# A two-layer cross-attention and feed-forward block on one core: the second attention starts from half of the first batch's maxima

**Profile.** The page is one execution under the profiler, slowest core; times in us unless marked ns, Lnnn a source line. Parts: engine busy times, 40 slices in busy tenths (PEclk is TensorE's granted clock), DMA queues, the critical chain, the costliest instruction groups (busy, mean ns, idle before and its releaser), DMA issues.

```text
span 382.3 us, 7294 instructions
## 1 busy us (share of the span) xinstructions
PE 338.0 (88%) x2768; PEld 222.4 (58%) x2768; DVE 246.3 (64%) x448; ACT 170.3 (45%) x289; POOL 121.6 (32%) x148
## 2 busy tenths in 40 slices
PE   4789989899979977797999997989897996999967
PEld 3466556455558965463666665656456653765655
DVE  2889787874445376877444447377576579736964
ACT  3236656457630726424556664354362343244202
POOL 6601000010010004101665555284253454463210
PEclk9769999999989899969999999999898999999987
DMA  5991000020200000010000050000130003000200
GB/s 170 410 419 50 2 3 2 2 55 2 57 0 3 2 0 2 2 51 4 2 2 2 3 112 3 2 0 3 49 65 2 0 5 82 3 0 20 69 14 14
DMA packets 8320, 16.07 MB, mean 42 GB/s; under 512 B 1888, under 2 KB 6112, under 8 KB 7392
## 3 DMA queue, kind: packets, MB, share of 16 engines
q1 hardware_dynamic: 8288, 15.62, 12.5%
HBM read 14.97 MB, written 0.59 MB: 41 GB/s over the span
## 4 chain that ended last, share of the span: by engine, by line
PE 65%; DVE 25%; issue 5%; DMA 1%; ACT 1%; POOL 1%; SPq 0%; DVEq 0%; POOLq 0%
PE psum L570 63%; DVE nm L1323 4%; DVE neg_max L1410 4%; DVE r_ko L1451 3%; DVE rden L1437 3%; DVE rden L1344 1%; DVE xn L1190 1%; PE psum L592 1%; DVE r_q L1217 1%; DMA early_sb<-in_early 1%; DVE r_q L1221 1%; DVE r_q L1240 1%; DVE stats L1178 1%; DVE r_p L1393 1%; POOL rstd L1074 1%
## 5 line engine op out<-in xcount | busy, mean ns | idle before, releaser
L1410 DVE TENSOR_REDUCE neg_max<-psum 128x2 f32<-128x768 f32 x64 | 60.2, 955 | 47.2 <-PE psum L570 47.1
L1003 ACT ACTIVATE r_p<-psum 128x1536 f32<-128x1536 f32 x32 | 46.4, 1451 | 48.1 <-PE psum L570 48.1
L1148 POOL TENSOR_TENSOR late_sb<-r_p 128x512 f32<-128x512 f32 x31 | 40.4, 1303 | 79.9 <-ACT r_p L1003 75.4
L570 PE MATMUL psum<-r_p,r_v 128*32 128x256 f32 (+1 forms) x512 | 51.7, 391 | 3.1 <-DVE r_ko L1438 3.1
L570 PE MATMUL psum<-r_q,r_ko 64*128 64x256 f32 x384 | 46.8, 376 | 0.0
L1073 POOL TENSOR_SCALAR veps<-mv 128x2 f32<-128x2 f32 x16 | 5.2, 322 | 129.3 <-DVE mv L1181 129.2
L1323 DVE TENSOR_REDUCE nm<-psum 128x2 f32<-128x512 f32 x64 | 39.7, 684 | 3.9 <-PE psum L570 3.9
L1149 POOL TENSOR_TENSOR late_sb<-late_sb,r_p 128x512 f32<-128x512 f32 x31 | 40.4, 1302 | 2.4
L935 ACT ACTIVATE r_p<-psum 128x1024 f32<-128x1024 f32 x32 | 31.0, 1021 | 19.0 <-PE psum L570 19.0
L570 PEld LDWEIGHTS psum<-r_q,r_ko 64*128 64x128 f32 x384 | 34.1, 187 | 7.0
L570 PEld LDWEIGHTS psum<-r_p,r_v 128*32 128x32 f32 (+1 forms) x512 | 22.9, 123 | 25.6 <-issue 11.5
(11 more groups left out here) (144 smaller groups left out, 559.1 us busy)
## 6 DMA issues: line engine op xcount, KB each, us to landing
r_q<-in_tw SPq DMA_DIRECT2D x4, 1024.0 KB, 15.7
r_q<-inverse_rows SPq DMA_DIRECT2D x4, 512.0 KB, 5.5
late_sb<-in_late SPq DMA_DIRECT2D x1, 1484.0 KB, 10.0
r_ko<-in_mem_k SPq DMA_DIRECT2D x4, 256.0 KB, 3.7
rows_sb<-in_rows SPq DMA_DIRECT2D x1, 836.0 KB, 6.7
r_q<-inverse_rows SPq DMA_DIRECT2D x2, 384.0 KB, 4.5
r_w<-in_wv SPq DMA_DIRECT2D x1, 512.0 KB, 10.8
r_w<-in_wk SPq DMA_DIRECT2D x1, 512.0 KB, 15.6
```

Source lines behind the costliest of these rows:

```text
L570: return nc.tensor.matmul(o, w, m, start=start, stop=stop, skip_group_check=True)
L1003: nc.scalar.activation(p1[:, at:at + 2].rearrange("p n k s -> p n (k s)"), scores1, ACT.Exp, scale=float(DK1) ** -0.5).then_inc(sem("s1_re ...
L1148: then(nc.gpsimd.tensor_tensor(to, p1[:, n:n + 2, 0, :], p1[:, n:n + 2, 1, :], ALU.add))
L1410: signal(nc.vector.tensor_reduce(neg_max1[:, b % 2, qt, :, c], psum[:, o:o + 2, 0:keys], AX.X, ALU.max, negate=True), kind)
```

**Timings so far.**

| What | Value |
|---|---|
| median of three runs | 382.54 us (378.89 to 383.27) |
| profiled execution, own time | 384.43 us |
| profiled execution, span | 382.3 us |
| mean granted TensorE clock | 0.951 |
| busy TensorE | 338.0 us, 88% |
| busy VectorE | 246.3 us, 64% |
| busy ScalarE | 170.3 us, 45% |
| busy GpSimd | 121.6 us, 32% |
| chain that ended last | TensorE 65%, VectorE 25%, issue 5% |

**Reference program.**

```python
x = x + L0_xattn(layernorm(x), ctx, ctx)   # 16 heads of 8
x = x + L0_ffn(layernorm(x))               # weights merged per batch from 8 experts
x = x + L1_xattn(layernorm(x), ctx, ctx)   # 16 heads of 64, 256 + 128 memory keys
x = x + L1_ffn(layernorm(x))               # top-2 routing, 4 gated experts, causal convolution
...
# L0_ffn, for batch b: g[b] = mean_s(gate(x[b])) over 8 experts
mW1[b] = W1 + sum_e g[b, e] * TW1[e];  mW2[b] = W2 + sum_e g[b, e] * TW2[e]
out[b] = gelu(x[b] @ mW1[b].T + mb1[b]) @ mW2[b].T + mb2[b]
...
# L1_xattn
scores = q @ k.T / sqrt(64);  attn = softmax(scores);  out = attn @ v
```

**Modification.** Slot 0 is reached after the maxima of four pairs of batch 0 (eight maxima). Those of its other four pairs, and everything of batch 1, are taken in slots, two pairs in slots 0, 5, 7, 9 and 11 and one pair in the others, until the lead is nine pairs as before. The maxima of batches 0 and 1 are split and transposed in halves of four pairs (`splits`), so `t1` runs six times in place of four. The merged layer's first matmuls (`u1`) of all batches still come ahead of slot 0; its `cubic`, `tanh`, `gate` and `y1` for batches 2 and 3, `y1` of batch 1 as VectorE reads it, and the normalisations and transpositions of batches 1 to 3 are put beside slots 0 to 9. The waits in the engines' parts follow. Six query units come ahead of slot 0 in place of eleven. `mw2` and the first two `ff_y` buffers change their place in SBUF. While maxima are made, small units have the one spare bank 7. GpSimd does the later batches' inverse roots and bias sums between its key sums.

```diff
         for c in range(2):
             small("u1", (b, c), "a", wide)
+    pairs = H // 2
+    def maxima(n, qt):
+        b, c = divmod(n, pairs)
+        double("a1", (b, c, qt), "v", narrow1[:2])
     u1(0)
     small("m2", (0,), "v", wide)
     step("cubic", (0,))
-    u1(1)
+    small("m2", (1,), "v", wide)
     step("tanh", (0,), "a")
-    small("m2", (1,), "v", wide)
     small("m2", (2,), "v", wide)
     step("gate", (0,))
+    small("m2", (3,), "v", wide)
+    small("u1", (1, 0), "a", wide)
+    small("y1", (0,), "v", wide)
+    small("u1", (1, 1), "a", wide)
+    small("v1", (3, 1), "v", wide)
+    for c in range(4, 6):
+        small("k1", (1, c), "a", wide)
+    step("norm", (2, 0))
+    small("xt2", (0,), "a", wide)
     step("cubic", (1,))
-    small("m2", (3,), "v", wide)
+    late = (2, 3, 4, 5)
+    for c in range(2):
+        small("q1", (0, c), "a", late)
     step("tanh", (1,), "a")
-    small("v1", (3, 1), "v", wide)
-    small("y1", (0,), "v", wide)
-    step("gate", (1,))
-    u1(2)
-    step("norm", (2, 0))
-    small("y1", (1,), "v", wide)
-    step("cubic", (2,))
-    small("xt2", (0,), "a", wide)
-    small("q1", (0, 0), "a", wide)
-    step("norm", (2, 1))
-    small("q1", (0, 1), "a", wide)
-    step("tanh", (2,), "a")
-    beside = [
-        [("gate", (2,), ""), ("u1", (3, 0), "a")],
-        [("u1", (3, 1), "a"), ("y1", (2,), "v")],
-        [("cubic", (3,), ""), ("norm", (2, 2), "")],
-        [("tanh", (3,), "A"), ("xt2", (1,), "a")],
-        [("gate", (3,), ""), ("xt2", (2,), "a")],
-        [("y1", (3,), "v"), ("k1", (1, 4), "a")],
-        [("k1", (1, 5), "a"), ("norm", (2, 3), ""), ("k1", (1, 6), "a")],
-        [("xt2", (3,), "a"), ("k1", (1, 7), "a")],
-    ]
-    pairs = H // 2
-    for c in range(pairs):
-        for qt in range(TB):
-            double("a1", (0, c, qt), "v", wide)
-        place(beside[c], wide)
-        if c + 2 < pairs:
-            small("q1", (0, c + 2), "a", wide)
-    step("parts1", (0,))
-    for c in range(3):
-        small("q1", (1, c), "a", wide)
-    small("t1", (0,), "v", wide)
-    for qt in range(TB):
-        double("a1", (1, 0, qt), "v", wide)
+    small("u1", (2, 0), "a", late)
+    for c in range(4):
+        maxima(c, 0)
+        small("q1", (0, c + 2), "a", late)
+        maxima(c, 1)
+        if c < 3:
+            small("u1", ((2, 1), (3, 0), (3, 1))[c], "a", late)
+        if c == 0:
+            step("gate", (1,))
+    step("parts1", (0, 0))
+    units.append(("y1", (1,), (6,), ""))
+    units.append(("t1", (0, 0), (7,), "v"))
+    def lead(n):
+        return n + 5 + min(4, max(0, (n - 3) // 2)) if n >= 0 else 3
+    def query_lead(n):
+        return lead(n) + (1 if 0 <= n < 4 else 2)
+    merged_layer = {
+        0: [("y1_out", (1,), ""), ("cubic", (2,), "")],
+        1: [("norm", (2, 1), ""), ("xt2", (1,), "a"), ("tanh", (2,), "A")],
+        2: [("gate", (2,), ""), ("k1", (1, 6), "a")],
+        3: [("y1", (2,), "v"), ("k1", (1, 7), "a"), ("cubic", (3,), "")],
+        4: [("norm", (2, 2), ""), ("tanh", (3,), "A")],
+        5: [("xt2", (2,), "a"), ("gate", (3,), "")],
+        6: [("y1", (3,), "v")],
+        8: [("norm", (2, 3), "")],
+        9: [("xt2", (3,), "a")],
+    }
+    split_at = {3: (0, 1), pairs - 1: (1, 0), pairs + 2: (1, 1), 2 * pairs - 1: (2, 2), 3 * pairs - 1: (3, 2)}
     finishing = {}
...
     for n in range(B * pairs):
         b, hp = divmod(n, pairs)
-        nb, nc_ = divmod(n + pairs + 1, pairs)
-        spare = narrow1[::2] if nb >= B else narrow1[2:]
-        if hp == pairs - 1 and b + 1 < B:
-            step("parts1", (b + 1,))
-        if nb < B:
-            double("a1", (nb, nc_, 0), "v", narrow1[:2])
+        ahead = [m for m in range(lead(n - 1) + 1, lead(n) + 1) if m < B * pairs]
+        spare = narrow1[2:] if ahead else narrow1[::2]
+        if n in split_at:
+            step("parts1", split_at[n])
+        if ahead:
+            maxima(ahead[0], 0)
         if hp == pairs - 1 and b == 2:
             step("inverse1", (b,))
         units.append(("s1", (b, hp), (2, 3, 4, 5), "a"))
-        if nb < B:
-            double("a1", (nb, nc_, 1), "v", narrow1[:2])
-        if hp == pairs - 1 and b + 1 < B:
-            small("t1", (b + 1,), "v", spare)
+        if ahead:
+            maxima(ahead[0], 1)
+        if n in split_at:
+            small("t1", split_at[n], "v", spare)
+        if ahead[1:]:
+            maxima(ahead[1], 0)
+        place(merged_layer.get(n, []), spare)
         place(finishing.get(n, []), spare)
         if n:
             after(n - 1)
-        fb, fc = divmod(n + pairs + 3, pairs)
-        if fb < B:
-            small("qk" if fb > 1 else "q1", (fb, fc), "a", spare)
+        if ahead[1:]:
+            maxima(ahead[1], 1)
+        for m in range(query_lead(n - 1) + 1, query_lead(n) + 1):
+            if m < B * pairs:
+                fb, fc = divmod(m, pairs)
+                small("qk" if fb > 1 else "q1", (fb, fc), "a", spare)
     after(B * pairs - 1)
     step("pass", (B - 2,))
     small("w1", (B - 1,), "v", narrow1[::2])
...
         p0 = r_p[:, :].rearrange("p (n j k s) -> p n j k s", n=4, j=2, k=2)
         p1 = r_p[:, 0:4 * KT1 * S].rearrange("p (n k s) -> p n k s", n=4, k=KT1)
         mw1 = r_p[:, 0:B * F].rearrange("p (b f) -> p b f", b=B)
-        mw2 = r_p[:, B * F:2 * B * F].rearrange("p (c b h) -> p c b h", c=FC, b=B)
+        mw2 = r_q[:, 4096:4096 + B * F].rearrange("p (c b h) -> p c b h", c=FC, b=B)
         wq1_sb, wk1_sb, wv1_sb, wo1_sb = (r_w[:, i * 1024:(i + 1) * 1024] for i in range(4))
         pick_max = r_w[:, 4096:4096 + pairs * P // 2].bitcast(BF16).rearrange("p (c m) -> p c m", c=pairs)
         u0 = [r_o[:, i * 1024:(i + 1) * 1024] for i in range(2)]
...
             first, second = slice(0, S), slice(S, 2 * S)
             return (second, first) if in_group(b, c) else (first, second)
+        def halves(b, c):
+            return (b, c // 4 if b < 2 else 2)
+        def pairs_of(b, h):
+            return slice(4 * h, 4 * h + 4) if b < 2 else slice(0, pairs)
+        splits = [halves(b, c) for b in range(B) for c in range(0, pairs, 4 if b < 2 else pairs)]
         def nm_buffer(b, part):
             return 2 if (b, part) == (0, 1) else b % 2
...
                 return mm
             def s1(o, b, c):
-                if c == 0:
-                    pe.wait_ge(sem("t1_read_v"), b + 1)
+                part = splits.index(halves(b, c))
+                if c == pairs_of(*splits[part]).start:
+                    pe.wait_ge(sem("t1_read_v"), part + 1)
                     pe.wait_ge(sem("pick_max_ready"), 1)
                 rows_ = [slice(j * DK1, (j + 1) * DK1) for j in range(2)]
                 for j in range(2):
                     matmul(bank(o + 2 * j).rearrange("p (k s) -> p k s", k=2), pick_max[rows_[j], c, :],
-                           nmt1[rows_[j], b % 2, :].unsqueeze(1).to_broadcast([DK1, 2, S]), stop=False)
+                           nmt1[rows_[j], part % 2, :].unsqueeze(1).to_broadcast([DK1, 2, S]), stop=False)
                 for j in range(2):
-                    matmul(bank(o + 2 * j + 1, slice(0, S)), pick_max[rows_[j], c, :], nmt1[rows_[j], b % 2, :],
+                    matmul(bank(o + 2 * j + 1, slice(0, S)), pick_max[rows_[j], c, :], nmt1[rows_[j], part % 2, :],
                            stop=False)
                 for kt in range(KT1):
                     for j in range(2):
...
                 add_bias(1, b, "b2")
-            for b in range(B):
-                inverse_root(2, b)
+            def merged_bias(b):
                 pool.wait_ge(sem("xn_ready"), 2 * B + b + 1)
                 add_bias(2, b, "bo1")
+            inverse_root(2, 0)
+            merged_bias(0)
+            inverse_root(2, 1)
             def prepare_taps():
...
                     to = key_sum[:, pair % 2]
                     then(nc.gpsimd.tensor_tensor(to, p1[:, n:n + 2, 0, :], p1[:, n:n + 2, 1, :], ALU.add))
                     nc.gpsimd.tensor_tensor(to, to, p1[:, n:n + 2, 2, :], ALU.add).then_inc(sem("key_sum_ready"), 1)
+                    if pair in (0, 4, 8):
+                        merged_bias(1 + pair // 4)
+                    if pair in (3, 6):
+                        inverse_root(2, 2 if pair == 3 else 3)
                     if b and hp == (2 if b == B - 1 else 4):
                         inverse_root(3, b - 1)
                     if b and hp == (3 if b == B - 1 else 5):
```

More of the change, by code:

```diff
@@ L406, in xattn_ffn_kernel @@
         ff_u = [r_o[:, b * 1024:(b + 1) * 1024] for b in range(B)]
-        ff_y = [r_q[:, 4096 + b * 1024:4096 + (b + 1) * 1024] for b in range(B)]
+        ff_y = [(r_p if b < 2 else r_q)[:, at:at + 1024] for b, at in enumerate((2048, 3072, 6144, 7168))]
         sums1 = r_k[:, 6144:8192]
@@ L538, in _ @@
                         sem("mem_k_loaded"), 16)
-            sp.wait_ge(sem("y1_filled"), B)
+            sp.wait_ge(sem("y1_filled"), 2)
```

(37 more changed lines are left out.)

**Effect.** New time over old: 1.0495, so slower.

The change made the kernel slower. The median of four runs is 403.29 us (398.05 to 404.67) against 382.06 us before. Two of the four count as slow runs, with a lower granted clock, so the ratio, 1.0495 with a 95% interval of 1.0414 to 1.0576, is that of the fast runs. The profiled execution took 398.05 us, its span is 396.3 us and its mean granted clock 0.966. The spans of the two traces differ by 14.0 us and the medians by 21.2 us: the traces show where the 14 us go, and the rest is not broken down.

What follows compares the result with a forecast made beforehand. VectorE was taken to set the pace just before the second attention, TensorE inside it. At most 9.2 us won, less 2 and 3 us of TensorE waits, gave about -4 us: 378 us, range 370 to 384.

Steps and rivals of the forecast that it cites:

- 19 us of VectorE's work: Ahead of the first scores: ten maxima 9.5 us, four cubic and gate steps 4.8, three merged outputs perhaps 5, moved into slots.
- the early start is not the gain: First exponential from 179.6 to near 161 us; TensorE's share of moved work lands in full slots, none of it removed.
- the strongest way to a slower kernel: In ten slots TensorE waits a whole 1.2 us step each: 12 + 2 - 9.2 gives +5, 387 us; chance 0.08.
- I take 0.3 us for each slot, 3 us in all: In the ten fuller slots, maxima queued behind 1.2 us VectorE steps hold TensorE, adding 3 us.
- about 2 us: Ahead of slot 0, eight maxima still pace TensorE: its 4.8 us wait for twenty, times 8 / 20.
- the 3.4 us of slow clock: TensorE's loss from 160 to 170 us at granted clock 0.66, about 3.4 us, counted as winnable.
- the forecast's own sum: Whole kernel: -9.2 + 2 + 3, about -4 us.
- -9.2 us of idle time and slow clock: Before the second attention, at most 5.8 us TensorE idle time from 150 to 180 us plus 3.4 us slow clock.

**Why the prediction was wrong.**

The forecast was 378 us, within 370 to 384, about 4 us faster. The measured median is 403.29 us, 5% slower.

**Main cause.** In slots 0 to 12 TensorE stood idle 18.6 us, where it had stood idle 0.85 us, because the moved work has three PSUM banks there in place of six and TensorE, working in order, waits for each bank's reader. Of the 18.6 us, 9.0 are waits for a maximum that still reads the only pair, 5.5 for the only spare bank, 2.4 for queries made too late and 1.7 for a normalisation. The slots had the same three banks before, with two maxima each; the waits for a maximum come from slots that now take four. What too few banks can cost is shown by the kernel before itself: with its order untouched and the stretch ahead of slot 0 kept to those three banks it took 413.94 us, 31 us more. That the moved merged layer is not needed for the loss is shown by putting it back ahead of slot 0 (with small units spread over four banks there): 403.75 us, 5.3% slower than before, and still 13.65 us of idle time in the slots.

Right in number, and partly by luck: the first exponential was forecast near 161 us, as 19 us of VectorE's work leave, and came at 161.6. VectorE's busy time up to it did fall by 18.5 us, but VectorE no longer set the pace ahead of slot 0 (busy 10.3 of the last 18.7 us); TensorE's busy time up to it fell by 17.3 us, and its idle time by 0.7 us. That the early start is not the gain was right too; TensorE's work arrived in slots that were full of it, and its busy time grew by 17.5 us there.

Right in kind: the strongest way to a slower kernel was named as maxima on one pair of banks and small units on one spare bank. It was priced at 1.2 us for each of ten slots and given 8 chances in 100. The waits measured 18.6 us over twelve intervals, about 1.5 us each, mostly for the maxima's own reductions and the spare bank; a step of 1.2 us stood before a maximum only once.

Wrong, the step that failed: "I take 0.3 us for each slot, 3 us in all", for TensorE's waits in the fuller slots. The measured idle time is 18.6 us. The step was priced by VectorE's share (4.4 rising to over 6 us in each 10), and VectorE's share was near that (48.65 us of 90.31, 5.4 in 10). But a pair of banks is held for the whole 0.96 us reduction however idle VectorE is otherwise: two maxima with no matmuls between them cost TensorE 1.10 us, each of the five times that they stood so in the slots. Cutting four VectorE steps in the slots to an eighth of their columns brought nothing that can be told from the change (401.89 us).

Wrong: "about 2 us" of waits for the eight maxima ahead of slot 0. It took the rate of a stretch with three pairs of banks. The measured idle time is 6.1 us, half of it because the units' bank counter put nearly all single-bank units on one bank; with them spread over four banks the idle time was 3.05 us.

Wrong: the 3.4 us of slow clock counted as won. The granted clock was 0.76 and 0.90 from 160 to 180 us, so about as much was lost again, from the gaps of slot 0 on.

With these sizes the forecast's own sum closes, up to slot 12: -9.2 us of idle time and slow clock taken as won, + 6.1 ahead of slot 0, + 17.75 in the slots (18.6 - 0.85), + 3.4 of slow clock gives +18 us, and the exponential of slot 12 was 17.2 us late. TensorE was busy as long up to there as before (208.5 against 208.3 us), so the delay is idle time. The two traces end 14 us apart; the medians differ by 21 us, and where the rest lies is open. What stays open is how much of the 18.6 us a deeper ring in the slots would return: scores and values hold five banks there, and no run had more than three free. Another order of the same units in the slots took 2.7 us of idle time away and returned nothing that can be told from the change (ratio to before 1.0446, the change 1.0495).

**What to carry to other kernels.**

Before work is moved into a stretch, count the buffers that the stretch leaves free, not only the idle time of its engines: a unit that follows another on the same bank, with no other work between them, costs the in-order producer the time of the reader plus the handover (here 1.10 us for a reduction of 0.96 us). Moving work into the gaps of an engine that is not full does not help if the engine that is full has to wait for it. And where several kinds of units share one round-robin counter, list which bank each one gets: here all seven in one loop got the same one.

**What the runs showed of the hardware.**

A shortage of banks was paid twice, as gaps and as clock. In the kernel before with the stretch ahead of slot 0 kept to three banks, TensorE stood idle 20.2 us of 59.3, mostly in gaps of 0.5 to 2.4 us, and the granted clock was 0.57, near its lower level of 1.2 GHz. On six banks the same stretch had 5.8 us of idle time of 30.8 and a granted clock of 0.89. The edit changed nothing but banks, and it cost 14.4 us of idle time and 14.0 us of slower matmuls (39.0 us busy in place of 25.0).

Gaps alone do not settle the clock: ahead of slot 0 the changed kernel was idle 6.1 of 18.7 us, with gaps of 0.3 to 1.4 us, at a granted clock of 1.00, and the clock fell (0.76 from 160 to 170 us) after gaps of 1.10, 1.10 and 2.18 us in slot 0. In two other kernels with that same order ahead of slot 0 the clock had fallen there already (0.66 from 150 to 160 us).
